# Chunked attention in a three-layer kernel: chunks of 128 instead of 256

### What does this kernel compute?

```python
def step(kv, inp):                       # over the chunks of a sequence
    qi, ki, vi = inp
    scores = jnp.einsum('bhid,bhjd->bhij', qi, ki) * diag[None]
    o_intra = jnp.einsum('bhij,bhje->bhie', scores, vi)
    o_inter = jnp.einsum('bhid,bhde->bhie', qi * q_dec[None, :, :, None], kv)
    kv = blk[None, :, None, None] * kv + jnp.einsum('bhjd,bhje->bhde', ki * k_dec[None, :, :, None], vi)
    return (kv, o_intra + o_inter)
...
q = _rope(jnp.einsum('bsd,ed->bse', x, wq) ...)
k = _rope(jnp.einsum('bsd,ed->bse', x, wk) ...)
return jnp.einsum('bse,de->bsd', o, wo)
```

### Which lines change?

Attention goes by chunks of 128. A unit computes four diagonal 128x128 blocks of scores into one bank and masks them with one operation. It computes three states of 128x128 into another bank, which VectorE chains: a copy, then twice "old state times the chunk's decay plus new". The products are four diagonal matmuls and three with a state. All scores now stand ahead of the query projection. The keys' transposes, the scaled values and the scaled queries cover three chunks of 128 instead of one of 256.

```diff
-            def mask(n, c):
+            def mask(n):
                 h = n // B
-                if c == 0:
-                    dve.wait_ge(pv_mm, n)
-                    dve.wait_ge(decay_in[h % 2], (h // 2 + 1) * 16)
-                dve.wait_ge(scores_mm, 2 * n + c + 1)
-                for a, b in ((0, HALF), (HALF, PAIR)):
-                    ins = nc.vector.tensor_tensor(probs[c][:, a:b], sc_ps[c][:, a:b], decay_sb[h % 2][:, 0:b - a], ALU.mult)
-                if c == 0:
-                    ins = nc.vector.tensor_copy(state[n % 2], sc_ps[0][:, PAIR:PAIR + DH])
-                ins.then_inc(masked[c], 1)
+                dve.wait_ge(pv_mm, n)
+                dve.wait_ge(decay_in[h % 2], (h // 2 + 1) * 16)
+                dve.wait_ge(scores_mm, 2 * n + 1)
+                nc.vector.tensor_tensor(probs, sc_ps[:, :].rearrange("p (t q) -> p t q", q=P),
+                                        decay_sb[h % 2][:, 0:P].unsqueeze(1).broadcast_to([P, SB, P]), ALU.mult).then_inc(masked, 1)
+            def carry(n):
+                h = n // B
+                dve.wait_ge(scores_mm, 2 * n + 2)
+                new = [st_ps[:, t * DH:(t + 1) * DH] for t in range(SB - 1)]
+                kept = [state[:, t * DH:(t + 1) * DH] for t in range(SB - 1)]
+                link(nc.vector.tensor_copy(kept[0], new[0]))
+                link(nc.vector.scalar_tensor_tensor(kept[1], kept[0], key_decay_sb[:, H + h:H + h + 1], new[1], ALU.mult, ALU.add))
+                nc.vector.scalar_tensor_tensor(kept[2], kept[1], key_decay_sb[:, H + h:H + h + 1], new[2], ALU.mult, ALU.add).then_inc(state_ready, 1)
...
             for n in range(UNITS):
                 if n >= 1:
                     split_output(n - 1)
-                mask(n, 0)
+                mask(n)
+                carry(n)
                 for p in projections(n, "scores"):
                     rotate(p)
-                mask(n, 1)
...
+            def scores(n):
+                g, b = n // GU, n % B
+                pe.wait_ge(roped, max(rotated.index(("q", n, b)), rotated.index(("k", g, b))) + 1)
+                pe.wait_ge(masked, n)
+                for t in range(SB):
+                    cols = slice(t * P, (t + 1) * P)
+                    ins = nc.tensor.matmul(sc_ps[:, cols], kT[g % 2][b][:, cols], qT[n % 2][:, cols], start=True, stop=True)
+                ins.then_inc(scores_mm, 1)
+            def states(n):
+                g, b = n // GU, n % B
+                pe.wait_ge(kv_copied, copied.index(("t", g, b)) + 1)
+                pe.wait_ge(v_scaled, n + 1)
+                pe.wait_ge(state_ready, n)
+                for t in range(SB - 1):
+                    cols = slice(t * DH, (t + 1) * DH)
+                    ins = nc.tensor.matmul(st_ps[:, cols], k_tok[g % 2][b][:, t, :], v_dec[n % 2][:, cols], start=True, stop=True)
                 ins.then_inc(scores_mm, 1)
...
-                for c in range(2):
-                    pe.wait_ge(masked[c], n + 1)
-                    if c == 1:
+                pe.wait_ge(masked, n + 1)
+                for t in range(SB):
+                    cols = slice(t * P, (t + 1) * P)
+                    if t == 1:
+                        pe.wait_ge(state_ready, n + 1)
                         pe.wait_ge(q_scaled, n + 1)
-                        nc.tensor.matmul(o_ps[:, HALF:], state[n % 2], q_dec[n % 2], start=True, stop=False, skip_group_check=True)
...
+                    if t >= 1:
+                        past_cols = slice((t - 1) * P, t * P)
+                        nc.tensor.matmul(o_ps[:, cols], state[:, past_cols], q_dec[n % 2][:, past_cols], start=True, stop=False)
+                    ins = nc.tensor.matmul(o_ps[:, cols], v_sb[g % 2][:, b * SB + t, :], probs[:, t, :], start=(t == 0), stop=True)
                 ins.then_inc(pv_mm, 1)
...
             for n in range(UNITS):
-                scores(n, 0)
+                scores(n)
+                states(n)
                 for p in projections(n, "scores"):
                     project(p)
-                scores(n, 1)
```

More of the change, by code:

```diff
@@ L41 @@
 LAG = 8
-HALF = S // 2
+PAST = S - P
 DEPTH = 2
@@ L141, in macaron_kernel @@
         decay_all = sb("decay_all", [P, 2, S])
-        decay_sb = [decay_all[:, u, :] for u in range(2)]
+        decay_sb = [decay_all[:, u, 0:2 * P] for u in range(2)]
         rope = shared[:, 4 * S:8 * S].rearrange("p (a s) -> p a s", s=S)
@@ L153, in macaron_kernel @@
         probs_all = sb("probs_all", [P, TOP_K * D])
-        PAIR = HALF + P
-        probs = [probs_all[:, c * PAIR:(c + 1) * PAIR] for c in range(2)]
+        probs = probs_all[:, 0:S].rearrange("p (t q) -> p t q", q=P)
         key_decay_sb = sb("key_decay_sb", [P, 2 * H])
@@ L164, in macaron_kernel @@
         state_sb = sb("state_sb", [P, E * EXP_COLS - (2 * KD * T + 4 * S + 10 * D)])
[L165 to L168, removed]
+        past = [state_sb[:, u * PAST:(u + 1) * PAST] for u in range(9)]
+        k_tok = [[past[2 * a + b].rearrange("p (t d) -> p t d", d=DH) for b in range(B)] for a in range(2)]
+        v_dec, q_dec, state = past[4:6], past[6:8], past[8]
         room = split_sb[:, :]
@@ L204, in macaron_kernel @@
         h_ps, aT_ps, y_ps = [bank[2], bank[3]], [bank[4], bank[5]], [bank[6], bank[7]]
-        o_ps, sc_ps = bank[1], [bank[2], bank[3]]
+        o_ps, sc_ps, st_ps = bank[1], bank[2], bank[3]
         res_ps = [bank[4 + i // 2][:, (i % 2) * D:(i % 2 + 1) * D] for i in range(TT)]
@@ L242, in macaron_kernel @@
         proj_mm, rope_read, roped = sem("proj_mm"), sem("rope_read"), sem("roped")
-        scores_mm, masked = sem("scores_mm"), sems("masked", 2)
+        scores_mm, masked, state_ready = sem("scores_mm"), sem("masked"), sem("state_ready")
         v_scaled, q_scaled = sem("v_scaled"), sem("q_scaled")
@@ L540, in add_rotated @@
                         pool.wait_ge(pv_mm, n - 1)
-                    nc.gpsimd.tensor_tensor(q_dec[n % 2], dst[:, HALF:], decay_sb[h % 2][:, HALF:], ALU.mult).then_inc(q_scaled, 1)
+                    nc.gpsimd.tensor_tensor(q_dec[n % 2].rearrange("p (t q) -> p t q", q=P), dst[:, P:].rearrange("p (t q) -> p t q", q=P),
+                                            decay_sb[h % 2][:, P:].unsqueeze(1).broadcast_to([P, SB - 1, P]), ALU.mult).then_inc(q_scaled, 1)
             for n in range(-1, UNITS):
@@ L576, in copy_projected @@
                     act_e.wait_ge(scores_mm, (g - 1) * GU * 2)
-                dst, src = k_tok[g % 2][b], src[:, 0:HALF]
+                dst, src = k_tok[g % 2][b], src[:, 0:PAST]
             nc.scalar.activation(dst, src.rearrange("p (t d) -> p t d", d=DH), ACT.Copy).then_inc(kv_copied, 1)
@@ L584, in scale_values @@
             if n >= 2:
[L585 to L589, removed]
+                act_e.wait_ge(scores_mm, 2 * (n - 2) + 2)
+            nc.scalar.activation(v_dec[n % 2].rearrange("p (t d) -> p t d", d=DH), v_sb[g % 2][:, b * SB:(b + 1) * SB - 1, :], ACT.Copy,
+                                 scale=key_decay_sb[:, h:h + 1]).then_inc(v_scaled, 1)
         def scale_results(act_e, l, i):
@@ L916, in combine, with attention_dve @@
                                                   ALU.mult, ALU.add)
-        def attention_dve(dve):
+        def attention_dve(dve, link):
             dve.wait_ge(const_in, 16 * (N_CONST + 2))
@@ L986, in _ @@
             norm_dve(dve, tick, 1)
-            split_last = attention_dve(dve)
+            split_last = attention_dve(dve, link)
             norm_dve(dve, tick, 2, split_last)
@@ L1178, in project @@
                     pe.wait_ge(roped, rotated.index(("k", n, b)) + 1)
-                    for t in range(2):
+                    for t in range(SB - 1):
                         cols = slice(t * P, (t + 1) * P)
@@ L1198, in project @@
                 ins.then_inc(proj_mm, 1)
-            def scores(n, c):
+            def scores(n):
                 g, b = n // GU, n % B
[L1203 to L1216, removed]
+                pe.wait_ge(roped, max(rotated.index(("q", n, b)), rotated.index(("k", g, b))) + 1)
[9 more added lines that the diff above has]
+                pe.wait_ge(state_ready, n)
+                for t in range(SB - 1):
+                    cols = slice(t * DH, (t + 1) * DH)
+                    ins = nc.tensor.matmul(st_ps[:, cols], k_tok[g % 2][b][:, t, :], v_dec[n % 2][:, cols], start=True, stop=True)
                 ins.then_inc(scores_mm, 1)
@@ L1225, in products @@
                     pe.wait_ge(kv_copied, copied.index(("v", g, b)) + 1)
-                for c in range(2):
-                    pe.wait_ge(masked[c], n + 1)
-                    if c == 1:
-                        pe.wait_ge(q_scaled, n + 1)
-                        nc.tensor.matmul(o_ps[:, HALF:], state[n % 2], q_dec[n % 2], start=True, stop=False, skip_group_check=True)
[L1231 to L1235, removed]
+                pe.wait_ge(masked, n + 1)
[3 more added lines that the diff above has]
+                        pe.wait_ge(state_ready, n + 1)
```

(13 more changed lines are left out.)

### What did one profiled run look like?

One profiled execution on the slowest core, in us unless ns is written; L12 is line 12 of the kernel. 1 busy time (PEld: TensorE's weight loads), 2 busy tenths in 40 slices (PEclk: granted clock), 3 DMA queues, 4 the chain that ended last, 5 costly groups with the idle time before them and its releaser, 6 DMA issues. The chain is left out here.

```text
span 605.2 us, 10044 instructions
## 1 busy us (share of the span) xinstructions
PE 521.4 (86%) x3340; PEld 450.5 (74%) x3340; DVE 325.9 (54%) x1024; ACT 142.9 (24%) x382; POOL 283.7 (47%) x308
## 2 busy tenths in 40 slices
PE   8589999999039999999999999999859899999900
PEld 7478988887017888889888988888748798888700
DVE  6843443343296647664766476656784343444316
ACT  4102222222234221222122212121510122222211
POOL 0275666664236335333533353443037466666432
PEclk9679999999559999999999999999866999999965
DMA  7969977781640110111111111110580723788154
GB/s 233 333 199 340 371 247 245 269 282 59 245 177 18 27 36 24 47 54 36 31 41 53 36 34 36 36 44 1 188 301 16 263 88 119 263 280 279 62 214 164
DMA packets 46656, 87.59 MB, mean 145 GB/s; under 512 B 6656, under 2 KB 27392, under 8 KB 46592
## 3 DMA queue, kind: packets, MB, share of 16 engines
q1 hardware_dynamic: 37376, 65.82, 32.9%
q0 software_dynamic: 6912, 18.88, 9.2%
q10 hardware_dynamic: 2304, 2.10, 1.0%
HBM read 74.19 MB, written 12.58 MB: 143 GB/s over the span
## 5 line engine op out<-in xcount | busy, mean ns | idle before, releaser
L534 POOL TENSOR_TENSOR shared<-shared 128x512 f32<-128x512 f32 x36 | 45.9, 1274 | 130.1 <-DVE shared L932 130.0
L870 DVE COPY oT_all<-bank 128x256 f32<-128x256 f32 x72 | 30.6, 425 | 125.2 <-PE bank L1072 125.2
L466 POOL DMA_INDIRECT decay_all<-xn_dram,ids x72 | 69.8, 969 | 53.9 <-PE bank L1072 45.3
L475 POOL DMA_INDIRECT z_dram<-probs_all,dest x72 | 71.0, 986 | 36.2 <-ACT probs_all L650 32.5
L1196 PE MATMUL bank<-split_sb 128*128 128x512 f32 x240 | 65.2, 407 | 1.2 <-issue 0.3
L1105 PE MATMUL bank<-w_ch_sb,oT_all 128*128 128x256 f32 x256 | 65.7, 379 | 0.0
L642 ACT ACTIVATE rot<-bank 128x224 f32<-128x224 f32 x72 | 25.7, 357 | 141.3 <-PE bank L1105 141.3
L951 DVE TENSOR_TENSOR split_sb<-bank,split_sb 128x512 fp32r<-128x512 f32 x32 | 22.1, 692 | 66.2 <-ACT split_sb L698 66.2
L1100 PE MATMUL bank<-w_exp_sb,oT_all 128*128 128x192 f32 x256 | 53.4, 331 | 2.9 <-issue 1.6
L1247 PE MATMUL bank<-split_sb 128*128 128x256 f32 x384 | 53.5, 289 | 1.5 <-DVE split_sb L951 1.5
L1100 PEld LDWEIGHTS bank<-w_exp_sb,oT_all 128*128 128x128 f32 x256 | 43.8, 189 | 10.3 <-issue 5.5
(11 more groups left out here) (141 smaller groups left out, 999.4 us busy)
## 6 DMA issues: line engine op xcount, KB each, us to landing
shared<-w_up_piece SPq DMA_DIRECT2D x32, 448.0 KB, 5.2
w_exp_sb<-w_exp SPq DMA_DIRECT2D x32, 384.0 KB, 9.0
shared<-w_down_piece SPq DMA_DIRECT2D x32, 256.0 KB, 4.2
w_ch_sb<-w_ch SPq DMA_DIRECT2D x16, 384.0 KB, 7.0
shared<-z_dram SPq DMA_DIRECT2D x12, 512.0 KB, 6.8
decay_all<-decay SPq DMA_DIRECT2D x16, 256.0 KB, 2.6
w_down_sb<-w_down SPq DMA_DIRECT2D x16, 192.0 KB, 7.9
xn_dram<-xn_sb ACTq DMA_DIRECT2D x16, 128.0 KB, 6.0
```

Source lines behind the costliest of these rows:

```text
L466: pool.indirect_dma_start(out=xg[s], out_offset=None, in_=xn_dram[l][:, :], in_offset=bass.IndirectOffsetOnAxis(ap=ids[:, SEQ[t]:SEQ[t] + ...
L475: pool.indirect_dma_start(out=z_dram[l][:, :], out_offset=bass.IndirectOffsetOnAxis(ap=dest[:, SEQ[t]:SEQ[t] + 1], axis=0), in_=y_sb[s], i ...
L534: nc.gpsimd.tensor_tensor(dst, rope_a[r % 2], rope_b[r % 2], ALU.add).then_inc(roped, 1)
L870: nc.vector.tensor_copy(xgT[s], xT_ps[s][:, 0:D].rearrange("p (k t) -> p k t", k=KD)).then_inc(xgT_ready[s], 1)
```

### How fast was the old version?

| | |
|---|---|
| median of 3 runs | 605.16 us (604.6 to 605.3) |
| profiled execution | 606.89 us, span 605.2 us |
| TensorE busy over the span | 521.4 us (86%), weight loads 450.5 us |
| VectorE busy | 325.9 us (54%) |
| GpSimd busy | 283.7 us (47%) |
| TensorE busy in 207 to 264 us (attention) | 56.28 of 57.00 us, granted clock 1.00 |
| scores matmuls (L1209), 256 columns, one pass | 380 ns mean |
| mask (L942), 128x256 and 128x128 | 420 and 281 ns mean, in 250 to 470 us |
| state copy (L944) | 281 ns mean |

### Faster or slower?

Slower: a run takes 1.1% more time than it did.

The changed kernel took 612.85 us (median of 10 runs, 609.75 to 615.06) and the kernel before 605.44 us (median of 10, 603.56 to 609.13): a ratio of 1.0111, with a 95% interval of 1.008 to 1.0142. It is slower by about 7 us.

The account below looks back on a forecast made before the run. Attention was bound by TensorE's fixed order, released by the end of VectorE's rotation. Terms of +10 us and +2 us were listed; the forecast was 615.5 us, between 609 and 620, slower with 0.88.

Parts of the forecast that it names:

- 10 us for 19 units with work behind: Attention: +0.5 us in each of 12 units with a key or value projection and 7 with transposes, these 0.1 more.
- The time between query projection and the next projection is the rotation's.: Attention units: the 3.82 us from query projection to next projection stay, since VectorE's rotation of the queries sets them.
- The short units: 13 short attention units: 0.5 us slack after GpSimd's addition takes up most of 0.6, leaving +0.15 us each, 2 us.
- nothing is won there: TensorE's fp32 matmuls per unit: 14 small ones take about 3.3 us, as much as the old 11, despite fewer columns.
- VectorE's new steps: Mask and state steps on VectorE cost about the old 1.5 us and may start the rotation 0.1 us late.
- The strongest way to the other side: Attention: matmuls run by columns, products fall to 1.5 us, rotation starts earlier; 602 us. Faster was given 0.08.

### Why was the prediction right, and the term that was mis-sized?

The forecast was 615.5 us with a range of 609 to 620 and slower as the likely side; 612.85 us was measured, 1.1% slower. The main cause is the one forecast: the second scores of each unit, 0.57 us that ran while VectorE rotated the queries, now stand ahead of the query projection with all the others, and TensorE waits for the rotation's end in their place. The kernel before, with its chunks of 256 and only the second scores and the second mask moved ahead in this way, took 621.12 us, and its attention stage grew from 226.0 to 240.4 us, by 14.4 us.

The terms that the forecast lists, 10 us for 19 units with work behind and 2 us for 13 short ones, make 617.2 us from the 605.2 before. The centre of 615.5 stands 1.7 us lower and no reason is given for it, so that part of its nearness to the measured time is luck.

- **The time between query projection and the next projection is the rotation's.** It was forecast to stay at 3.82 us whatever runs in it. That held: 3.83 us in the changed kernel, 3.82 us with the old sizes in the new order, 3.81 us with the three states moved into it. In the changed kernel TensorE waits 0.75 us there in each of 18 units, 13.5 us by the profile, where before only weight loads were seen waiting, 0.3 us each. With the three state matmuls put behind the query projection in 12 units the kernel took 605.8 us, 7 us less than the changed one. With a third of the rotation left out, the attention stage of the changed kernel shrank by 20.8 us.
- **The short units.** They were to lose a slack of 0.5 us ahead of the scores and then 0.15 us each. The slack was used up, TensorE now waits 0.53 us for GpSimd's addition 12 times (three of these at the start of a value unit that follows a short one), and the units grew by 0.07 us, from 6.67 to 6.74.
- **The mis-sized term: "nothing is won there".** The forecast priced 128 columns of one matmul record (a record, of which an fp32 matmul shows two, is there called a pass) at 0.118 us, from the value projection, and so 14 small matmuls at 3.3 us, no less than the 11 old ones. They took 1.48 + 1.56 = 3.04 us for 28 records, 0.109 us each, against 1.02 + 0.57 + 1.74 = 3.33 us before (scores with state, second scores, products of a value unit). A nearer row gave the better price: the old products, 1024 fp32 columns in 1.74 us, come to 0.109 us for 128 columns of a record. Between the kernel with the old sizes in the new order and the changed one, which differ in the sizes and what goes with them, the stage fell from 240.4 to 232.2 us, by 8.2 us. So the change is +14.4 us of order and -8.2 us of size, +6.2 us in all, where the listed terms had +12 us and almost nothing for the size (0.09 us off the products of a unit); the units with a projection behind grew by 0.3 us and not by 0.5 us. This is why the time came out under the centre of the range. The new sizes in the old order were not run, so the split into two terms holds for this one path from the old kernel to the new.
- **VectorE's new steps.** The forecast let them start the rotation 0.1 us late. In a value unit the rotation starts 1.68 us after the query projection, as it did before, and 1.66 us with the steps shortened. With one copy in place of the three chained steps (1.05 us from the first start to the last end became 0.55) the kernel took 614.41 us, no less than the changed one. They cost next to nothing.
- **The strongest way to the other side.** For 602 us the forecast named matmuls that run by their columns, products of 1.5 us, and a rotation that starts earlier because one mask is behind it no more. The first two parts came true nearly (1.56 us). The third did not: in both kernels the rotation starts 1.68 us after the query projection, which now begins 1.48 us into the unit and not 1.02.

The rows of the kernel before for the second scores (338.55 to 339.12, 0.57 us) and for the rotation's start, 1.68 us after the query projection at 337.07, for which VectorE had waited 0.45 us:

```profile
338.55 0.81 PE L1209 MATMUL bank<-shared 128*128 128x256 f32 x4
339.12 1.68 PE L1247 MATMUL bank<-split_sb 128*128 128x256 f32 x12
```
```profile
338.75 0.69 DVE L930 TENSOR_TENSOR shared<-bank,rot 128x512 f32<-128x512 f32 x1 [0.45 <-PE bank L1196]
```

That an fp32 matmul went by its columns is seen where the old sizes ran: two records of 256 columns took 0.43 us (429.09 to 429.52), 0.84 ns a column of a record, and the seven matmuls of the products in the changed kernel took 1.56 us for 14 records of 128, 0.87 ns a column:

```profile
429.09 0.60 PE L1230 MATMUL bank<-state_sb 128*128 128x256 f32 x2
...
429.52 0.82 PE L1233 MATMUL bank<-probs_all,xn_sb 128*128 128x256 f32 x4
```

The Trainium skill ("TensorE: Matmul & The Clock Gate", section "Step-by-step: what each phase is for") says that columns stream into the array one per cycle, so that a matmul's share of the time goes by its columns. These rows agree with the proportion within 4% and not with the rate: at the granted clock of 1.00 (2.4 GHz) a cycle is 0.42 ns, and a column took twice that in each of the two records of an fp32 matmul. The Trainium skill ("Perfetto Trace Analysis", section "Matmuls") also says that larger matmuls are more efficient than smaller ones where possible; between 128 and 256 fp32 columns these rows show 4% of that, while an eighth of the columns was saved (1792 for 2048).

### What carries over to other kernels?

Work on the busiest engine that runs in the shadow of another engine's latency is free only where it stands: before moving it, measure the fixed stretch (here from the query projection to the next one, 3.8 us) and count what remains inside it. Fewer columns and 12 us less busy time on TensorE came out as more waiting, and three matmuls moved into the stretch in 12 units were worth 7 us. Take the price of a new size from the rows of the kind of matmul that changes. Judge such a change by the starts of the next dependent instruction, and by old sizes in the new order and the reverse, since the two effects had opposite signs.

### What was not expected of the hardware?

- Small fp32 matmuls, each with weight loads of its own, ran at almost the rate of those twice as wide: 0.111 us a record of 128 columns in the products, against 0.215 us for 256. The 16 records of the value projection, also 128 columns wide, took 0.118 us each (1.89 us), so that a price taken from one line was 6% too high for the other. Why those are slower was not tried.
- "Busy" hid a wait. By its busy time TensorE was occupied for 56.3 of 57.0 us in 207 to 264 us of the kernel before, and yet the weight loads show 0.3 us of waiting for VectorE in 30 units. The ends of matmuls are modelled, and a wait of 0.96 us at a weight load in the changed kernel appears as only 0.75 us at the matmul:

```profile
337.79 1.86 PEld L1190 LDWEIGHTS bank<-wkv_sb,shared 128*128 128x128 f32 x16 [0.96 <-DVE shared L929]
337.79 2.05 PE L1190 MATMUL bank<-wkv_sb,shared 128*128 128x128 f32 x16 [0.75 <-DVE shared L929]
```
